# Test features multiplied by an operand laid in PSUM, in a pixel-similarity kernel bound by TensorE

### What is the reference?

```python
NMEM, NSEQ, C, WF, HF, WL, HL, ALPHA = 30, 16, 256, 22, 22, 88, 88, 20.0
tr = train_feats -> (nseq, c, nmem * p2)            # p2 = 22 * 22 = 484
te = test_feat   -> (nseq, c, p2)
tr = tr / sqrt(sum over c of tr * tr)
te = te / sqrt(sum over c of te * te)
sim = einsum('bij,bik->bjk', te, tr)                # 484 x 484 for each (sequence, memory)
p = softmax(softmax_temp * sim, over the pixels of one memory)
pmt_down = einsum('mnij,mnj->mni', p, labels_down)  # labels_down: train_labels at 22 x 22
pmt = bilinear(pmt_down, (88, 88))
mean, std = mean and std of pmt over the 30 memories
out = exp(ALPHA / (1 + std ** 2) - ALPHA) * mean + x
```

### What does the change do?

The scaling of the test features was one operation of three factors on VectorE, in four halves of 242 columns: features x temperature x inverse norm, all in SBUF. Now ScalarE lays temperature x inverse norm in a PSUM bank (`te_bank`, the bank that also holds `line_bank`) after slot 4 of body 2, and VectorE multiplies the features by it in two products of 484 columns. Rounding moves from after slot 0 of body 3 to after slot 5 of body 2, and the remainder on GpSimd from after slot 1 to after slot 0 of body 3. The first step of the root writes to PSUM, so that the second reads from there. The addition of 1 to the spread is made by GpSimd with a tile of ones.

```diff
-MIX = 8
+MIX = 9
...
+        ones = sb("ones", [WL, GX * UPS])
...
+        te_bank = psum[1][:, 3, 0:PIX]
...
+            def heat_test(n):
+                act.wait_ge(evened, n + 1)
+                act.wait_ge(te_rkb_in, n * 16 + 16)
+                act.wait_ge(const_in, 48)
+                act.activation(te_bank, te_rkb[:, :], ACT.Copy, scale=tempc[:, 0:1]).then_inc(te_heated, 1)
+
             def round_test(n, par):
-                act.wait_ge(te_scaled, n * 2 * CC + 2 * CC)
+                act.wait_ge(te_scaled, n * CC + CC)
...
             def certify(n):
-                act.wait_ge(inverted, n * 2 + 4)
+                act.wait_ge(inverted, n + 2)
...
+            heat_test(0)
             round_test(0, 0)
...
-                        if i == 3 and u == 0:
+                        if i == 2 and u == 4:
+                            heat_test(n + 1)
+                        if i == 2 and u == 5:
                             round_test(n + 1, 1 - par)
...
+            pool.memset(ones[:, :], 1.0).then_inc(inited, 1)
...
                     pool.tensor_tensor(spreads[:, :], both[:, :], terms[:, 2, :], ALU.add).then_inc(mixed, 1)
+                    pool.wait_ge(mixed, done + 7)
+                    pool.tensor_tensor(spreads[:, :], spreads[:, :], ones[:, :], ALU.add).then_inc(mixed, 1)
...
-                    if i == 3 and u == 1:
+                    if i == 3 and u == 0:
                         rest_test(n + 1, 1 - par)
...
-                    dve.tensor_scalar(bits, n_sum.bitcast(I32), 1, None, ALU.arith_shift_right).then_inc(root, 1)
+                    dve.tensor_scalar(n_y.bitcast(I32), n_sum.bitcast(I32), 1, None, ALU.arith_shift_right).then_inc(root, 1)
...
-                    dve.tensor_scalar(bits, bits, -1.0, float(MAGIC), ALU.mult, ALU.add).then_inc(root, 1)
+                    dve.tensor_scalar(bits, n_y.bitcast(I32), -1.0, float(MAGIC), ALU.mult, ALU.add).then_inc(root, 1)
...
-            def scale_test(n, c, half):
-
-                if c == 0 and half == 0:
-                    dve.wait_ge(te_rkb_in, n * 16 + 16)
-                at = slice(half * (PIX // 2), (half + 1) * (PIX // 2))
-                dve.scalar_tensor_tensor(out=te_sc[:, c, at], in0=te_raw[:, c, at], scalar=tempc[:, 0:1], in1=te_rkb[:, at],
-                                         op0=ALU.mult, op1=ALU.mult).then_inc(te_scaled, 1)
+            def scale_test(n, c):
+
+                if c == 0:
+                    dve.wait_ge(te_heated, n + 1)
+                dve.tensor_tensor(te_sc[:, c, :], te_raw[:, c, :], te_bank, ALU.mult).then_inc(te_scaled, 1)
...
-                dve.tensor_scalar(inverse[:, :], spreads[:, 2:2 + HL], 1.0, None, ALU.add).then_inc(inverted, 1)
-                dve.wait_ge(inverted, n * 2 + 3)
-                dve.reciprocal(inverse[:, :], inverse[:, :]).then_inc(inverted, 1)
+                dve.reciprocal(inverse[:, :], spreads[:, 2:2 + HL]).then_inc(inverted, 1)
...
                         if i == 2 and u >= 4:
-                            scale_test(n + 1, u - 4, 0)
-                            scale_test(n + 1, u - 4, 1)
+                            scale_test(n + 1, u - 4)
...
                 pe.wait_ge(evened, n + 1)
+                pe.wait_ge(te_scaled, n * CC + CC)
```

More of the change, by code:

```diff
@@ L179, in build @@
             sem(k) for k in ("squared", "added", "normed", "root", "mulled", "rounded", "rest"))
-        te_squared, te_added, te_scaled, te_rounded, te_ready = (
-            sem(k) for k in ("te_squared", "te_added", "te_scaled", "te_rounded", "te_ready"))
+        te_squared, te_added, te_heated, te_scaled, te_rounded, te_ready = (
+            sem(k) for k in ("te_squared", "te_added", "te_heated", "te_scaled", "te_rounded", "te_ready"))
         scored, exped, summed = sem("scored"), sem("exped"), sem("summed")
@@ L489, in weigh @@
                     pool.wait_ge(evened, n + 2)
-                    pool.wait_ge(inverted, n * 2 + 2)
+                    pool.wait_ge(inverted, n + 1)
                     pool.wait_ge(blended, n * 2 + 2)
@@ L515, in finish @@
                 pool.tensor_tensor(blend[:, :], certain[:, :], xin[:, :], ALU.add).then_inc(blended, 1)
+            pool.wait_ge(inited, 13)
             pool.sem_inc(paired, 1)
@@ L644, in invert @@
                 dve.wait_ge(certified, n + 1)
-                dve.tensor_scalar(inverse[:, :], spreads[:, 2:2 + HL], 1.0, None, ALU.add).then_inc(inverted, 1)
-                dve.wait_ge(inverted, n * 2 + 3)
-                dve.reciprocal(inverse[:, :], inverse[:, :]).then_inc(inverted, 1)
+                dve.reciprocal(inverse[:, :], spreads[:, 2:2 + HL]).then_inc(inverted, 1)
             dve.sem_inc(divided, DIVIDED0)
             dve.sem_inc(summed_up, 1)
-            dve.sem_inc(inverted, 2)
+            dve.sem_inc(inverted, 1)
             dve.sem_inc(summed, SUMMED0)
@@ L657, in _ @@
                 inverse_root(0, step)
-            for k in range(2 * CC):
-                scale_test(0, k // 2, k % 2)
+            for c in range(CC):
+                scale_test(0, c)
             for q in range(ROUND):
@@ L663, in _ @@
                 inverse_root(1, step)
-            dve.wait_ge(inited, 12)
+            dve.wait_ge(inited, 13)
             def sequences(guarded):
@@ L744, in _ @@
             pe.wait_ge(const_in, 48)
-            pe.wait_ge(inited, 9)
+            pe.wait_ge(inited, 10)
             norm(0, 0, 0)
```

### What did one profiled run look like?

One profiled execution on the slowest core, in us unless ns is written; L12 is line 12 of the kernel. 1 busy time (PEld: TensorE's weight loads), 2 busy tenths in 40 slices (PEclk: granted clock), 3 DMA queues, 4 the chain that ended last, 5 costly groups with the idle time before them and its releaser, 6 DMA issues.

```text
span 2769.0 us, 59766 instructions
## 1 busy us (share of the span) xinstructions
PE 2684.9 (97%) x15694; PEld 2204.8 (80%) x15694; DVE 2470.3 (89%) x5463; ACT 2104.3 (76%) x4887; POOL 1963.1 (71%) x1216
## 2 busy tenths in 40 slices
PE   3999999999999999999999999999999999999996
PEld 2888888888888888888888888888888888888885
DVE  3998998999989998899989989899899998999896
ACT  4777777777777777777777777777777777777775
POOL 5676766767677676776767667676776767777675
PEclk9999999999999999999999999999999999999998
DMA  6766667676666766677666676766667676776764
GB/s 224 195 187 195 176 181 211 181 196 178 187 184 179 194 183 198 177 202 196 188 190 180 185 203 182 197 178 188 181 180 193 187 196 177 198 201 186 194 178 129
DMA packets 245972, 520.08 MB, mean 188 GB/s; under 512 B 40808, under 2 KB 175696, under 8 KB 245561
## 3 DMA queue, kind: packets, MB, share of 16 engines
q1 hardware_dynamic: 245561, 515.55, 66.9%
HBM read 511.93 MB, written 3.51 MB: 186 GB/s over the span
## 4 chain that ended last, share of the span: by engine, by line
PE 85%; issue 6%; DVE 4%; POOL 2%; DMA 1%; ACT 1%; DVEq 0%; SPq 0%; POOLq 0%; ACTq 0%
PE banks L730 81%; PE banks L714 4%; DVE te_both L592 2%; POOL tsc_all L464 1%; DVE junk L611 1%; ACT hi_all L370 1%; DMA labd<-lab_down 1%; DMA raw_all<-L_conv_train_labels 0%; DVE lo_all L585 0%; PE banks L740 0%; DVE banks L576 0%; DMA rkb<-rkd 0%; DVE num L611 0%; ACT banks L382 0%; DVEq L609 0%
## 5 line engine op out<-in xcount | busy, mean ns | idle before, releaser
L382 ACT ACTIVATE banks<-banks 121x484 f32<-121x484 f32 x1920 | 1078.8, 562 | 577.0 <-PE banks L730 573.4
L730 PE MATMUL banks<-hi_all,te_hi 128*121 128x484 f32 x3840 | 1478.3, 385 | 34.9 <-POOL te_lo L474 22.5
L730 PE MATMUL banks<-lo_all,te_hi 128*121 128x484 f32 x3840 | 1471.5, 383 | 0.0
L611 DVE CUSTOM_DVE_ANT_0 junk<-banks,labb 121x484 bf16<-121x484 f32 x1920 | 1231.0, 654 | 180.1 <-ACT banks L382 142.1
L458 POOL TENSOR_TENSOR sumsq<-sq_all 128x484 f32<-128x484 f32 x496 | 627.3, 1265 | 759.4 <-ACT sq_all L363 736.2
L730 PE MATMUL banks<-hi_all,te_lo 128*121 128x484 f32 x3840 | 1152.1, 381 | 0.0
L464 POOL TENSOR_TENSOR tsc_all<-raw_all,rkb 128x968 f32<-128x968 f32 x483 | 1141.9, 2364 | 10.1 <-DMA rkb<-rkd 10.1
L585 DVE TENSOR_TENSOR lo_all<-tsc_all,hi_all 128x968 fp32r<-128x968 f32 x482 | 861.6, 1788 | 57.7 <-ACT hi_all L370 53.4
L730 PEld LDWEIGHTS banks<-hi_all,te_hi 128*121 128x121 f32 x3840 | 700.6, 182 | 199.4 <-issue 44.7
L730 PEld LDWEIGHTS banks<-hi_all,te_lo 128*121 128x121 f32 x3840 | 700.9, 183 | 144.6
L730 PEld LDWEIGHTS banks<-lo_all,te_hi 128*121 128x121 f32 x3840 | 701.0, 183 | 139.1
(11 more groups left out here) (52 smaller groups left out, 557.3 us busy)
## 6 DMA issues: line engine op xcount, KB each, us to landing
raw_all<-L_conv_train_feats SPq DMA_DIRECT2D x500, 484.0 KB, 7.5
rkb<-rkd SPq DMA_DIRECT2D x484, 242.0 KB, 7.4
labb<-labd SPq DMA_DIRECT2D x482, 228.8 KB
te_both<-L_conv_test_feat SPq DMA_DIRECT2D x17, 484.0 KB, 8.3
te_both<-L_conv_train_labels SPq DMA_DIRECT2D x32, 226.9 KB, 9.5
te_rkb<-rkd SPq DMA_DIRECT2D x17, 242.0 KB, 8.0
rkd<-rk_rows SPq DMA_DIRECT2D x256, 2.8 KB
one<-quotd SPq DMA_DIRECT2D x68, 58.6 KB
```

What stands on the lines that cost most here:

```text
L382: act.activation(bank, bank, ACT.Exp, accum_out=column(den, par, s, t)).then_inc(exped, 1)
L611: dve.tensor_tensor_reduce(out=junk[t][:, :], in0=s_bank[(s * JT + t) % BANKS], in1=labb[s % LAB][:, :], scale=1.0, scalar=0.0, op0=ALU.mu ...
L730: mm = pe.matmul(s_bank[(s * JT + t) % BANKS], te_part(te, par, c, t), part[s % PART][:, c, :], start=(k == 0), stop=(k == 5))
```

### How long did it take before?

| what | value |
|---|---|
| median time (3 runs) | 2769.84 us (2768.72 to 2771.37) |
| profiled execution: time, span | 2770.78 us, 2769.0 us |
| granted clock, mean over the span | 0.996 |
| busy: PE, DVE, ACT, POOL | 2684.9 (97%), 2470.3 (89%), 2104.3 (76%), 1963.1 (71%) us |
| chain that ended last: PE, issue, DVE, POOL, ACT | 85%, 6%, 4%, 2%, 1% |
| root's second step on VectorE (L572), 82 of them | mean 0.716 us; its first, from PSUM (L568), 0.279 us |
| addition of 1 ahead of the reciprocal (L645), 17 of them | mean 1.625 us |
| remainder of the test features on GpSimd (L474), 17 of them | mean 3.219 us |
| first score product | starts 53.23 us into the span |

### Faster or slower?

Run time went up by 3.5%.

The changed kernel takes 2867.18 us (median of 5 runs, 2865.77 to 2868.01), against 2769.84 us before: 1.035 times as long, with a 95% interval of 1.0335 to 1.0364. That is 97 us slower, where 12 us faster were forecast.

A forecast was written before the change was run, and what follows sets the result against it. The prediction took TensorE to bound the kernel: 2769.8 - 12 (scaling) - 1 (start) = 2757, rounded to 2758 us for added work in the tail. Range 2752 to 2769 us, 8 times in 10; faster 0.76, same 0.16, slower 0.08.

The forecast's parts named there:

- TensorE bounds the kernel, and about 18 us are to be had at the scaling: Body where VectorE scales the test features: 34.93 us against 33.21, about 1.1 us lost in each of 16 sequences.
- The gain of less than 1 us that was counted for the start: Start of the kernel: less than 1 us to be won, entered in the sum as 1.
- The products with a PSUM operand take 0.66 us, the root's step 0.28 us, and the addition goes: VectorE, per sequence: scaling 6.2 to 1.3 us, root's step from 0.72 us five times, an addition of 1.6 us gone.
- ScalarE's wait at the end of slot 5 is as long as the old one, 50.8 us in total: ScalarE waits for the second product at the end of slot 5, one slot earlier; 50.8 us expected, as before.
- a delay of 3.4 us passes within the 6.5 us that six banks allow: Estimated delay of 3.4 us against 6.5 us allowed; called thin, so 12 of the 18 us counted as won.
- laying the operand: Work added on ScalarE by the change, put at 0.56 us.
- the sum: Forecast time: 2769.8 - 12 - 1 = 2757, rounded to 2758 us for the added work in the tail.
- The slower outcome was put at 2784 us, by a late rounding behind GpSimd's crowded slot: ScalarE's wait and GpSimd's gathers, addition, 3.2 us remainder delay rounding; TensorE loses 2 us a sequence; slower 0.08.

### Why was the prediction wrong?

The main cause of the slowdown is that ScalarE rounds the test features one slot earlier. In each sequence it then stands 2.8 us and works off its backlog for some 11 us without a pause, and in the slots behind that a train remainder on VectorE is kept waiting by GpSimd for 7.5 us, until TensorE stands still for want of it. With rounding alone put back (in a kernel whose GpSimd remainder had been put back too) the time fell from 2868.6 to 2750.9 us, 118 us; the old kernel with the two moves alone took 2891.4 us.

- **TensorE bounds the kernel, and about 18 us are to be had at the scaling.** Right. With the new operations at the old places of rounding and remainder, the kernel took 2750.9 us, 19 us less than before, and TensorE had no waits left in the loop above 0.2 us in total. The body with the scaling went from 34.9 to 33.7 us. The gain of less than 1 us that was counted for the start did not come: the first score product starts 54.0 us into the changed kernel, 53.2 us before.
- **The products with a PSUM operand take 0.66 us, the root's step 0.28 us, and the addition goes.** Right: 0.645 us and 0.280 us were measured, and the 27.6 us of the addition are gone. The Trainium skill, page "SBUF — State Buffer", section "Who interferes with whom", says that a VectorE instruction with at most one SBUF input, outside its two-port modes, does not contend with GpSimd; the trace agrees, as 484 columns took 0.640 to 0.657 us in all 34 cases, where 242 columns from SBUF had taken 0.465 to 2.505 us.
- **ScalarE's wait at the end of slot 5 is as long as the old one, 50.8 us in total, and a delay of 3.4 us passes within the 6.5 us that six banks allow.** This is the step that failed. The size of the delay was right: 2.8 us of waiting in each sequence and 0.66 us for laying the operand (0.56 us were forecast) make 3.4 us. That it agrees is in part luck, as the forecast of the wait came from a total: 16.3 of the old 50.8 us stood at the start, so that the old wait was 2.2 us in each sequence. The banks held too: TensorE waited 0.3 us in total for VectorE's weighing. But only the banks were looked at. What counted was the other thing that TensorE needs, the train remainder, issued by VectorE and executed only when GpSimd lets it. It was priced nowhere in the sum; one in each sequence took 8.6 us, where the usual one takes 1.9 us. That cost 4.6 us of waiting and 2.5 us at half the granted clock; measured over the two bodies it was 7.2 us a sequence, 115 us in all; 2750.9 + 115 = 2866 us, against 2867.2 measured.
- **The slower outcome was put at 2784 us, by a late rounding behind GpSimd's crowded slot.** The right neighbourhood and the wrong path: putting GpSimd's remainder back to the slot behind changed nothing (2868.6 us), nor did cutting it in two (2869.7 us), and TensorE never waited for a rounding.
- **Is it ScalarE's stop itself, or the shut-out behind it?** With both moves kept and one wait more that makes GpSimd pause for VectorE once in a sequence, the time was 2780.2 us; with the GpSimd remainder back and such a wait, 2776.1 us, against 2868.6 us without it. ScalarE's stop was 45.7 us in both. So 87 to 93 us of the loss run through the shut-out. The old kernel with the two moves alone points the same way: ScalarE's stop is twice as long there (5.6 us), and it lost 7.6 us a sequence against the kernel before, hardly more than the 7.3 us that the changed kernel lost against the one with both moves put back. The 25 to 29 us that still part these kernels from 2750.9 us are not split further: part of it is long train remainders that are left (5.3 us in each sequence of the second kernel, with 19.8 us of waiting on TensorE in all; 6.7 us in two sequences of the first, each followed by 3.4 us at the lower clock).

What stays open is the rule by which a waiting VectorE operation gets in. In the kernel before and in the 2750.9 us kernel each train remainder got in at the first end of a GpSimd operation, also where the next one followed at once. In all four kernels that round early and have no pause, one in each sequence did not, over three ends or more, and it got in only where GpSimd ran out of work. That was always behind ScalarE's burst (the backlog that it works off without a pause), and in these cases the input of the GpSimd operations behind the next one lay ready; but operations without any wait of their own let VectorE in elsewhere, so readiness alone is not the rule. Nor does the order of the program decide: in the kernel with both moves kept and GpSimd's pause (2780.2 us) the train remainder behind the paused one met the same operations in all 16 sequences, and got in between them in 14 (3.3 us) but not in two (6.7 us). No run took ScalarE's stop away at the early place, either, so how its burst brings the state about is argued from the timelines and not shown. A stop alone does not do it: at the old place, in the kernel before, ScalarE stood 2.2 us in each sequence and then worked 7.2 us without a pause, and no train remainder was shut out.

### What carries over to other kernels?

When GpSimd and VectorE both work on SBUF operands, look where a VectorE operation on TensorE's path is issued into a stretch in which GpSimd has work without a gap: it can be shut out for the whole stretch, and one wait that makes GpSimd pause was worth some 90 us here. Be wary of moving a consumer to the first place where its input may be ready: its engine may wait there, in order, as ScalarE did here for 2.8 us, and what it feeds afterwards comes in a burst. A delay must be held against everything that the busiest engine needs, and not against its buffers alone. Test a change of operations and a change of places apart; here the new operations gained 19 us, and the moves cost 116 us.

### What did the runs show of the hardware?

- A VectorE operation with two SBUF inputs (128 x 968, 1.16 us undisturbed) was held over three to four ends of back-to-back GpSimd operations, for 7.5 us in the changed kernel. GpSimd lost nothing by it: its test remainder took 2.3 us there, and 3.2 us in the kernels where VectorE had got in ahead of it.
- With one and the same sequence of operations, such a VectorE operation got in between two GpSimd operations 14 times (3.3 us) and twice was held over two ends more, until GpSimd stopped (6.7 us).
- While TensorE stood still for 4.2 us, its granted clock fell to 0.50 and stayed there for 6.8 us, 5.3 us of them with TensorE at work again; 4.6 us of waiting in a sequence so cost 7.2 us. Waits of up to 0.9 us, in the kernel with GpSimd's remainder put back and its pause (2776.1 us), left the clock at 1.00.
